# Attention turns on TensorE written out, and waits and orders at the edges of experts and turns moved

### What does this kernel compute?

```
x = x + 0.5 * ffn(layernorm(x))
x = x + attn(layernorm(x))
x = x + 0.5 * ffn(layernorm(x))

ffn(x):   # 8 experts, 2 of them per token, hidden 1024
    logits = x @ router_w + router_b
    probs, expert = softmax(top_2(logits))
    # each expert takes at most cap = int(1.2 * 2 * 4096 / 8) = 1228 rows, in order; later ones are dropped
    rows = scatter(x, expert, position)
    h = rows @ w_c_fc + b_c_fc;  g = rows @ w_gate + b_gate
    o = silu(h * g) @ w_c_proj + b_c_proj
    return sum over both picks of prob * o[expert, position]

attn(x):  # 16 heads of 64
    q, k, v = x @ W_q, x @ W_k, x @ W_v;  a = sigmoid(x @ W_gate + b_gate)
    for t in tokens:
        S = a_t[:, None] * S + k_t[:, None] * v_t[None, :]
        o_t = q_t @ S
    return o @ W_o
```

### Which lines change?

On TensorE the eight attention turns are written out one after the other. Its output projection starts one head pair earlier and waits for the last pair's low part only in front of the last three of the first tile's 24 matmuls. The other engines keep their loops; in them ScalarE makes the second head pair's decays while it copies the values, and VectorE scales the last head pair's keys and queries ahead of splitting the sixth pair's output. At an expert's end TensorE transposes the next expert's first rows ahead of the down-projections of group 1 and not in their midst, ScalarE and VectorE split these rows ahead of the next weights, and the rows are loaded ahead of the first stores. After the first expert block, four of the eight first gathers no longer wait for the last expert. In the second block VectorE adds the earlier gathered rows during the last expert, and the output is stored in 17 transfers instead of 32.

```diff
--- before.py
+++ after.py
@@ -372,6 +372,8 @@
                 if not last:
                     stage_fc(r, e + 1)
                     stage_proj(r, e + 1)
+                    load_rows(r, e + 1, 0)
+                    load_rows(r, e + 1, 1)
                 elif r == 0:
                     stage_attention(0, fc_split, E * 8)
                     stage_attention(1, fc_split, E * 8)
@@ -379,10 +381,7 @@
                     stage_attention(3, xg_turned, E * NG)
                 for t in range(4):
                     store_y(r, e, t)
-                if not last:
-                    load_rows(r, e + 1, 0)
-                    load_rows(r, e + 1, 1)
-                elif r == 0:
+                if last and r == 0:
                     stage_attention(4, s_split, E * UNITS)
                 for t in range(4, Y_TILES):
                     store_y(r, e, t)
@@ -404,10 +403,11 @@
                 with sp.Fori(0, E - 1) as e:
                     expert(r, e, False)
                 expert(r, E - 1, True)
-            with sp.Fori(0, TILES) as i:
-                sp.wait_ge(combined, TILES + i + 1)
-                sp.dma_start(out[0, bass.ds(i * P, P), :], x[:, bass.ds(i, 1), :].rearrange("p a c -> p (a c)")).then_inc(stored, 16)
-            sp.wait_ge(stored, TILES * 16)
+            spans = [(i, 2) for i in range(0, TILES - 2, 2)] + [(TILES - 2, 1), (TILES - 1, 1)]
+            for i, n in spans:
+                sp.wait_ge(combined, TILES + i + n)
+                sp.dma_start(out[0, i * P:(i + n) * P, :].rearrange(tok, p=P), x[:, i:i + n, :]).then_inc(stored, 16)
+            sp.wait_ge(stored, len(spans) * 16)
 
 
         @block.gpsimd
@@ -438,9 +438,9 @@
                                                 xn[:, i, :], None, bounds_check=ROWS - 1,
                                                 oob_is_err=False).then_inc(scattered[i // QT], 16)
 
-                def gather(into, k, i, landed):
+                def gather(into, k, i, landed, stored_rows=expert_out):
                     j = k * TILES + i
-                    pool.indirect_dma_start(into, None, expert_out,
+                    pool.indirect_dma_start(into, None, stored_rows,
                                             bass.IndirectOffsetOnAxis(ap=read_slot[:, j:j + 1], axis=0)
                                             ).then_inc(landed, 16)
 
@@ -451,8 +451,7 @@
 
                 def combine_from(i):
 
-                    if i >= SUPER:
-                        pool.wait_ge(combined, i - SUPER + 1)
+                    pool.wait_ge(combined, i - SUPER + 1)
                     for k in range(TOPK):
                         gather(got4[:, i % SUPER, k, :], k, i, rows_got[i % SUPER])
 
@@ -467,9 +466,14 @@
                                           ).then_inc(factors_made, 1)
 
                 if r == 0:
+
+                    wait_stored(E - 1)
+                    pool.wait_ge(s_split, (E - 1) * UNITS + 2 * HJ)
+                    for i in range(SUPER):
+                        gather(got4[:, i, 0, :], 0, i, rows_got[i], expert_out[0:(E - 1) * CAP, :])
                     wait_stored(E)
-                    for b in range(SUPER):
-                        combine_from(b)
+                    for i in range(SUPER):
+                        gather(got4[:, i, 1, :], 1, i, rows_got[i])
                     for s in range(NSUP):
                         for g in range(NPAIR):
                             if s + 1 < NSUP and g < SUPER:
@@ -610,10 +614,9 @@
                 with pe.Else():
 
                     pe.drain().then_inc(up_done, HJ)
-                down(r, e, 1, range(2))
                 if not last:
                     turn(r, e + 1, 0)
-                down(r, e, 1, range(2, 3))
+                down(r, e, 1, range(3))
                 with pe.If(wide1):
                     down(r, e, 1, range(3, 4))
                 with pe.Else():
@@ -719,12 +722,14 @@
                     m.then_inc(o_done, 1)
 
                 def out_projection(s):
-                    pe.wait_ge(ot_split, s * NPAIR + NPAIR)
+                    pe.wait_ge(ot_split, s * NPAIR + NPAIR - 1)
                     for b in range(SUPER):
                         if b >= 2:
                             pe.wait_ge(wo_added, s * SUPER + b - 1)
                         ps = [(g, a, v) for g in range(NPAIR) for a, v in passes(ot, wo)]
                         for i, (g, a, v) in enumerate(ps):
+                            if b == 0 and i == len(ps) - 3:
+                                pe.wait_ge(ot_split, s * NPAIR + NPAIR)
                             m = pe.matmul(bank[3 + b % 2][:, 0:C], a[:, g, b * P:(b + 1) * P], v[:, g, :],
                                           start=(i == 0), stop=(i == len(ps) - 1))
                         m.then_inc(wo_done, 1)
@@ -769,9 +774,8 @@
                 project_z(0, 0)
                 project_qk(0, 0)
                 values(0)
-                with pe.Fori(0, NSUP - 1) as s:
-                    supertile(s, False)
-                supertile(NSUP - 1, True)
+                for s in range(NSUP):
+                    supertile(s, s == NSUP - 1)
 
             for r in range(2):
                 route(r)
@@ -868,10 +872,10 @@
                 act.wait_ge(g_copied, (u + 1) * UNITS)
                 act.sem_inc(biases_used, 1)
                 if not last:
+                    turned(r, e + 1, 0)
                     act.wait_ge(fc_staged, u * 32 + 64)
                     for k in range(8):
                         split_fc(u + 1, k)
-                    turned(r, e + 1, 0)
                 elif r == 0:
                     split_attention(0)
                     split_attention(1)
@@ -947,8 +951,10 @@
                     for n in range(2 * SUPER):
                         act.wait_ge(v_done, s * 8 + n + 1)
                         copy(v_sb[:, n // 2, n % 2 * 512:n % 2 * 512 + 512], bank[5 + n % 2][:]).then_inc(v_copied, 1)
-                        if n == SUPER:
+                        if n == SUPER - 1:
                             log_decay(s, 1)
+                        elif n == SUPER + 1:
+                            decays(s, 1)
 
                 def supertile(s, last):
                     for g in range(NPAIR):
@@ -958,9 +964,9 @@
                             log_variance(s + 1)
                         turned_keys(s, g)
                         seed_states(s, g)
-                        if g + 1 < NPAIR:
+                        if 0 < g < NPAIR - 1:
                             decays(s, g + 1)
-                        elif not last:
+                        elif g and not last:
                             split_x(s + 1)
                         if g:
                             split_o(s, g - 1)
@@ -1177,6 +1183,11 @@
                     i = v.tensor_tensor(xt_lo[buf][:, kc, 0:w], bank[6 + kc][:, 0:w],
                                         as_f32(xt_hi[buf][:, kc, 0:w]), ALU.subtract)
                 i.then_inc(xt_split, 1)
+
+            def add_earlier(tiles):
+                for i in tiles:
+                    v.scalar_tensor_tensor(x[:, i, :], got[0][:, i, :], weight1[:, i:i + 1], x[:, i, :],
+                                           ALU.mult, ALU.add).then_inc(row1_added, 1)
 
             def expert(r, e, last):
                 u = r * E + e
@@ -1234,15 +1245,19 @@
                     dve.drain().then_inc(hg_made, HJ)
                     dve.drain().then_inc(s_split, HJ)
                 dve.wait_ge(s_split, (u + 1) * UNITS)
+                if not last:
+                    turned(r, e + 1, 0)
+                elif r:
+                    dve.wait_ge(earlier_got, TILES * 16)
                 for t in range(4, Y_TILES):
-                    if not last and t < 8:
-                        split_fc(u * 8 + 8, 2 * (t - 4))
-                        split_fc(u * 8 + 8, 2 * (t - 4) + 1)
-                    if not last and t == 7:
-                        turned(r, e + 1, 0)
+                    if not last and t < 7:
+                        for k in ((0, 1), (2, 3, 4), (5, 6, 7))[t - 4]:
+                            split_fc(u * 8 + 8, k)
                     if last and r == 0 and t in (6, 8):
                         split_attention((t - 6) // 2)
                     y_out(t)
+                    if last and r:
+                        add_earlier(range((t - 4) * 6, min((t - 3) * 6, TILES)))
 
             def add_rows(r, i, got_rows):
 
@@ -1256,10 +1271,6 @@
                         ins.then_inc(combined, 1)
 
             def combine_last():
-                dve.wait_ge(earlier_got, TILES * 16)
-                for i in range(TILES):
-                    v.scalar_tensor_tensor(x[:, i, :], got[0][:, i, :], weight1[:, i:i + 1], x[:, i, :],
-                                           ALU.mult, ALU.add).then_inc(row1_added, 1)
                 for i in range(TILES):
 
                     dve.wait_ge(rows_got[i], (TILES // SUPER * TOPK + 1 if i < SUPER else 1) * 16)
@@ -1395,9 +1406,11 @@
```

(4 more changed lines are left out.)

### Where does the old version spend its time?

The page is one execution under the profiler, slowest core; times in us unless marked ns, Lnnn a source line. Parts: engine busy times, 40 slices in busy tenths (PEclk is TensorE's granted clock), DMA queues, the critical chain, the costliest instruction groups (busy, mean ns, idle before and its releaser), DMA issues.

```text
span 2384.2 us, 38690 instructions
## 1 busy us (share of the span) xinstructions
PE 2025.1 (85%) x13967; PEld 1799.6 (75%) x13968; DVE 1263.0 (53%) x3160; ACT 1130.6 (47%) x2054; POOL 298.3 (13%) x332
## 2 busy tenths in 40 slices
PE   5169999999995989898988999983399999999990
PEld 5158889898985777787877788873398899988890
DVE  6345555555455647474564756545254545564544
ACT  1055566655453535354453644520366556665540
POOL 1720000000002101110010110006300000000226
PEclk9999999999997999999999999975699999999995
DMA  6242221222121000000000000002411221222224
GB/s 259 103 144 81 97 86 55 71 97 97 37 87 53 15 11 11 14 12 13 10 10 10 14 13 0 1 1 91 158 52 69 93 80 48 73 91 97 76 60 142
DMA packets 95402, 150.90 MB, mean 63 GB/s; under 512 B 9583, under 2 KB 76678, under 8 KB 94068
## 3 DMA queue, kind: packets, MB, share of 16 engines
q1 hardware_dynamic: 83008, 116.46, 14.3%
q0 software_dynamic: 12288, 32.91, 4.4%
HBM read 98.84 MB, written 51.15 MB: 63 GB/s over the span
## 4 chain that ended last, share of the span: by engine, by line
PE 66%; DVE 11%; PEld 7%; issue 6%; POOL 6%; ACT 2%; DMA 1%; PEldq 1%; DVEq 0%; POOLq 0%; SPq 0%; ACTq 0%
PE bank L567 27%; PE bank L586 12%; PE bank L638 5%; PE bank L728 4%; PEld bank L586 4%; POOL expert_in L436 4%; PE bank L662 4%; PEld bank L567 3%; PE bank L682 2%; DVE wide L1343 2%; PE bank L716 2%; POOL halves L443 2%; PE bank L531 2%; PE bank L708 2%; DVE wide L1366 1%
## 5 line engine op out<-in xcount | busy, mean ns | idle before, releaser
L567 PE MATMUL bank<-halves 128*128 128x512 f32 (+2 forms) x3744 | 770.4, 366 | 22.3 <-DVE halves L1177 22.3
L567 PEld LDWEIGHTS bank<-halves 128*128 128x128 f32 x3744 | 648.9, 191 | 128.0 <-issue 24.6
L586 PE MATMUL bank<-halves 128*128 128x256 f32 (+1 forms) x3288 | 403.2, 283 | 3.0 <-issue 3.0
L586 PEld LDWEIGHTS bank<-halves 128*128 128x128 f32 (+1 forms) x3288 | 397.3, 189 | 5.7 <-issue 4.8
L834 ACT ACTIVATE temp<-bank,bias_now 128x512 f32<-128x512 f32 (+1 forms) x312 | 200.3, 642 | 367.6 <-PE bank L567 367.3
L1190 DVE SCALAR_TENSOR_TENSOR temp<-bank,bias_fc,temp 128x512 f32<-128x512 f32 (+1 forms) x312 | 216.3, 693 | 225.9 <-ACT temp L834 222.4
L638 PE MATMUL bank<-halves 128*128 128x512 f32 x1152 | 290.4, 404 | 2.0 <-DVE halves L1317 2.0
L1197 DVE TENSOR_TENSOR halves<-temp,halves 128x512 fp32r<-128x512 f32 (+1 forms) x312 | 198.1, 635 | 126.6 <-ACT halves L790 123.5
L638 PEld LDWEIGHTS bank<-halves 128*128 128x128 f32 x1152 | 215.6, 192 | 51.1 <-DVE halves L1317 2.4
L790 ACT ACTIVATE halves<-temp 128x512 fp32r<-128x512 f32 (+1 forms) x313 | 184.9, 591 | 10.0
L443 POOL DMA_INDIRECT halves<-expert_out,read_slot x96 | 104.2, 1085 | 672.7 <-DMA expert_out<-rows 648.0
(11 more groups left out here) (155 smaller groups left out, 2124.2 us busy)
## 6 DMA issues: line engine op xcount, KB each, us to landing
expert_out<-rows SPq DMA_DIRECT2D x144, 128.0 KB, 1.7
wide<-in_L_ffn_w_c_fc SPq DMA_DIRECT2D x16, 1024.0 KB, 5.4
wide<-in_L_ffn_w_gate SPq DMA_DIRECT2D x16, 1024.0 KB, 7.6
wide<-in_L_ffn_w_c_proj SPq DMA_DIRECT2D x16, 1024.0 KB, 5.4
wide<-expert_in SPq DMA_DIRECT2D x32, 512.0 KB, 4.9
expert_in<-halves SPq DMA_DIRECT2D x9, 1024.0 KB
x<-in_L_attn_x SPq DMA_DIRECT2D x4, 1024.0 KB, 9.3
out_x<-x SPq DMA_DIRECT2D x32, 128.0 KB, 2.5
```

Of the source, the lines that this page charges most:

```text
L567: m = pe.matmul(bank[at + b][:, 0:w], a[:, kc, j * P:(j + 1) * P], v[:, kc, 0:w], start=(i == 0), stop=(i == len(ps) - 1))
L586: mm = pe.matmul(bank[4 + t % 2][0:m, 0:C], a[:, j, o:o + m], v[:, j, :], start=(k == 0), stop=(k == len(ps) - 1))
```

### What were the times without the change?

| | |
|---|---|
| median of three runs | 2385.33 us |
| profiled execution, its own time | 2385.95 us |
| span of its profile | 2384.2 us |
| TensorE (PE) busy | 2025.1 us, 85% |
| PE weight loads (overlapping) | 1799.6 us, 75% |
| VectorE (DVE) busy | 1263.0 us, 53% |
| ScalarE (ACT) busy | 1130.6 us, 47% |
| GpSimd (POOL) busy | 298.3 us, 13% |
| chain that ended last: PE / DVE / PE weight loads / issue / POOL | 66% / 11% / 7% / 6% / 6% |

### Faster or slower?

New time over old: 0.9645, so faster.

The kernel after takes 2301.11 us, the median of four runs (2299.34 to 2304.3), against 2385.65 us before: a ratio of 0.9645, with a 95% interval of 0.9631 to 0.9658.

A forecast was written before the change was run, and what follows sets the result against it. TensorE, busy for 85% of the span, was taken to bound the kernel in the experts and attention. The terms 27 + 18 + 9 + 5 + 4 + 1 = 64 us gave 2321 us, range 2305 to 2342.

The forecast's parts named there:

- The loop's edges: TensorE's attention loop: written out, all turn starts should look like the unstalled one; 22 + 2.5 us and some more, 27 us.
- The fear that instructions written out come too late: Attention on TensorE: each of 64 head pairs might stall 1.7 us, 109 us, about 2430 us; slower given 0.04.
- The output projection's wait: Attention: the 11.4 us wait in eight turns is covered by 21 matmuls, some returning before the third tile; 9 us.
- The last head pair: Attention: the last pair's key transposes wait 1.66 us a turn for VectorE and lose about a split; 5 us in all.
- The second pair's 1.05 us: Attention: the second pair's wait hangs on VectorE's order and not on the decays, so it stays.
- The experts' edges: Next expert's first up-projection: its eleven waits for VectorE's split, 22.3 us, fit under the down-projections; 18 us taken.
- Four gathers ahead of attention: Ahead of attention: four gathers of 1.085 us leave the path; 4 us.
- The end: After the last expert: 32 gathers still go one by one; earlier adds and larger stores are worth at most 1 us.

### Why the kernel became faster by more than was forecast

The main cause of the 84.5 us that the kernel became faster is the loop. Five of the looped turns on TensorE began with some 5 us in which the engine had nothing to wait for; with the loop alone put back into the kernel after, it took 2334.7 us instead of 2301.1, and with the loop alone written out in the kernel before, 2351.0 us instead of 2385.7 (2382.0 where that kernel was measured beside it). That is 31 to 35 us, about two fifths of the gain. The order at the experts' edges (15 to 19 us), the output projection's wait (13.5 us) and VectorE's adds at the end (9.5 us) make up most of the rest.

The forecast was 64 us. What it lacked is spread over four terms that all err the same way: the loop, the output projection, the end, and the routing of the second block, which it left out. One of them failed in its mechanism and not only in its size, the end; with 10 us there in place of 1 the same sum would have given 73 us and 2312 us, inside the stated range of 2305 to 2342.

Point by point, as the prediction had them:

- **The loop's edges, forecast at 27 us: right in kind, too small.** The forecast priced the idle time, 22 us, and had 5 us for slower matmuls behind it (2.5 us for the first transposes, the rest a guess). With the loop put back the idle time came to about 21 us, as forecast, and the slower matmuls to 11 us: TensorE was busy in attention for 742.9 us in place of 731.8. The stall has a second half: TensorE's clock, at its higher level (2.4 GHz) before, falls to the lower one (1.2 GHz) while the engine stands still, and behind a stalled start a stretch of 4 us is at 0.50, where a start without a stall stays at 1.00. The first scores of a turn take 2.08 us there and 1.16 us otherwise. Measured in attention alone, the writing out is worth 32.0 us (loop put back) to 35.7 us (loop alone written out). The stalls go with the fetching of instructions: both programs with this loop made 81 transfers on the instruction queue, the five without it 73; at each of the five stalls one transfer begins within 1 us of its start and one in its midst, and the sixth edge has neither stall nor transfers; and with the loop kept but its body cut from 776 to 584 matmuls the queue made 33 and no turn began with such a stall. The Trainium skill's page "Runtime: NRT & Kernel Launch", section "Instruction fetch mechanics", says that a taken branch whose target is not in the current window has to fetch it first; the 5 us at the edges and the extra transfers agree. The two-page window of that sentence is not what was seen on TensorE: the shorter body made five transfers in its first turn and none from its second to its seventh.
- **The fear that instructions written out come too late: did not come true.** Turn starts wait 0.73 us, and turns lie 95.0 us apart throughout.
- **The output projection's wait, forecast at 9 us: too small.** The wait was 11.4 us, and the forecast held back some of it for a wait that might return in front of the output projection's third tile; none did. With the old wait alone put back, turns were 1.5 us longer (96.5 against 95.0) and attention 13.5 us. The last output products, which ran at a lower clock for part of their time, account for about 1.8 us of it (13.55 against 11.72 us).
- **The last head pair, forecast at 5 us: about right.** Its wait fell from 1.66 to 1.06 us a turn, 4.8 us in eight turns. No run has this edit alone, but it is about what is left of a turn's gain: 2.1 us (97.1 to 95.0), of which 1.5 us belong to the output projection. The second pair's 1.05 us stayed, as forecast.
- **The experts' edges, forecast at 18 us: right.** With the old order alone put back, both blocks together took 18.9 us longer (between the kernels before and after the two blocks differ by 15.4 us), and the wait of 22.4 us in eleven pieces returned.
- **Four gathers ahead of attention, forecast at 4 us: right.** The stretch ahead of attention became 3.5 us shorter (28.3 to 24.8); no run has this edit alone.
- **The end, forecast at 1 us at most: the step that failed.** The prediction said that 32 gathers go out one by one after the last expert and that adding the earlier rows sooner and storing in larger pieces is worth 1 us at most. The trace of the kernel before had the counter-evidence: the first of these gathers took 10.40 us and the others about 0.95, while VectorE ran 32 adds for 12.74 us. With the adds alone put back into the kernel after, the first gather took 10.39 us again, in place of 0.94, and the span grew by 9.5 us. So the adds on VectorE held GpSimd's gather up, and moving them under the down-projections of the last expert took 9.4 of the 10.0 us off the end; the remaining 0.6 us, with the output stored in larger pieces, is within the 1 us forecast. The page "SBUF — State Buffer" of the Trainium skill, section "Who interferes with whom", has this as a rule for VectorE instructions with two inputs in SBUF against a GpSimd operation that reads SBUF; the adds read two tensors there and the gather its slots, and the 10.40 against 0.95 us agree. That the two meet at SBUF, and not elsewhere, no run here shows.
- **Block 2's routing, forecast at nothing: 6.0 us less, and its cause is only half known.** The forecast had no term for it. TensorE's mean clock in this stretch was 0.52 before and 0.55 after; PE's busy time fell from 43.5 to 37.4 us for the same work. Some ten us into it 4 us were at 0.50 before, with 21 matmuls in them, and at 1.00 after, with 40; later both are at 0.50. In the kernels tried the stretch took about 117.6, 120.6 or 123.6 us with the same instructions in it: 123.6 with the output projection's wait put back, 120.5 with the loop put back, 120.7 with the experts' edges put back. So of these two kernels the stretch is longer where the clock falls sooner, and no single edit of the change can be credited with the 6.0 us: writing out the loop alone in the kernel before left it at 123.7. What sets the moment of the fall stays open.

Also open is why the sixth edge of the loop never stalls, in the kernel before nor with the loop put back: there the turn after it fetched no instructions at all.

### What carries over to other kernels?

When TensorE stands still, price the stall and the slower clock behind it: the 5 us at a loop's edge cost 6.6 us here (103.7 us from turn to turn, in the middle of five, against 97.1). Look at a loop's edges for idle time marked "issue", and count the instruction queue's transfers: a loop body that is fetched again at each pass is better written out, or made shorter. Before calling the end of a kernel paced by its gathers, compare the duration of the first one with that of the others; here one of 10.4 us among those of 0.95 was ten times the whole forecast for that stretch.

### What did the hardware show that was not expected?

- VectorE's adds of two SBUF tensors held a gather on GpSimd for 9.5 us (10.39 against 0.94 us).
- A loop of 776 matmuls a pass stalled at five of its six edges for about 5 us, one of 584 at none.
- The same routing took about 117.6, 120.6 or 123.6 us, with PE busy for 37.4, 40.4 or 43.5 us at a mean granted clock of 0.55, 0.53 or 0.52.
